# The output bias of sixteen experts: from a one-row matmul to a gated add

### What does this kernel compute?

```python
xn = xf / rms * norm_weight                              # 2048 tokens x 128
probs = softmax(xn @ router_weight.T + router_bias)      # 2048 x 16
_, idx = top_k(logits.T, 128)                            # each expert's 128 tokens
xe = xn[idx]
h = gelu(einsum('ecd,efd->ecf', xe, fc1_weight) + fc1_bias[:, None, :])
y = einsum('ecf,edf->ecd', h, fc2_weight) + fc2_bias[:, None, :]
gates = take_along_axis(probs.T, idx, axis=1)
contrib = (y * gates[:, :, None]).reshape(-1, d)
output = zeros.at[flat_idx].add(contrib)
gate_sums = zeros.at[flat_idx].add(gates)
output = where(gate_sums > 0, output / gate_sums, output)
```

### What does the change do?

The product with the row of ones is taken out. The bias comes from the host already repeated over 128 partitions (1 MB instead of 8 KB, into another part of on-chip memory, at the same place of the SyncE queue but without the wait for `x_route`). In the step `take` GpSimd multiplies the expert's bias by the gates, and in `y` VectorE's scaling of the bank becomes one operation that multiplies by the gate and adds that product. The model's price for `y` goes from 1.5 to 1.1, so `schedule` lays out the order anew.

```diff
-             "take": ("scalar", 0.25, 0.28), "hidden": ("vector", 1.1, 0.69), "y": ("vector", 1.5, 0.5),
+             "take": ("scalar", 0.25, 0.28), "hidden": ("vector", 1.1, 0.69), "y": ("vector", 1.1, 0.5),
...
-        fc2b = xrow[0:1, :, :].rearrange("p a d -> p (a d)")[:, 0:E0 * D]
+        fc2b = rest1[:, 1024:1024 + E0 * D]
+        gated_bias = rest1[:, 3072:3072 + BATCH * D].rearrange("p (i d) -> p i d", d=D)
...
                 elif kind == "candidates":
-                    sp.wait_ge(x_route_ready, 1)
-                    sp.dma_start(fc2b, fc2b_d.rearrange("(o e) d -> o (e d)", o=1)).then_inc(fc2b_in, 16)
+                    sp.dma_start(fc2b, fc2b_d).then_inc(fc2b_in, 16)
...
+                elif kind == "take":
+                    pool.wait_ge(fc2b_in, 16)
+                    pool.wait_ge(taken_in[n % BATCH], 16 * (n // BATCH + 1))
+                    pool.tensor_scalar(gated_bias[:, n % BATCH, :], fc2b[:, D * n:D * (n + 1)],
+                                       taken[:, n % BATCH, D + n:D + n + 1], None, ALU.mult).then_inc(gated_bias_ready, 1)
...
                     dve.tensor_copy(weighted[:, n % 2, D:D + 1], gate)
-                    dve.tensor_scalar(weighted[:, n % 2, 0:D], bank[6][:, 0:D], gate, None, ALU.mult
-                                      ).then_inc(side_read, 1)
+                    dve.wait_ge(gated_bias_ready, n + 1)
+                    dve.scalar_tensor_tensor(weighted[:, n % 2, 0:D], bank[6][:, 0:D], gate, gated_bias[:, n % BATCH, :],
+                                             ALU.mult, ALU.add).then_inc(side_read, 1)
...
                 elif kind == "y":
-                    if n == 0:
-                        pe.wait_ge(fc2b_in, 16)
                     if n % BATCH == 0:
                         pe.wait_ge(gelu0_ready, n // BATCH + 1)
                     pe.wait_ge(fc2_in[n % 2], 16 * (n // 2 + 1))
-                    pe.matmul(out[:, 0:D], ones_row[:, :], fc2b[:, D * n:D * (n + 1)], start=True, stop=False)
                     for a in range(FT):
                         mm = pe.matmul(out[:, 0:D], hidden0[:, n % BATCH, P * a:P * (a + 1)],
-                                       fc2T[:, n % 2, P * a:P * (a + 1)], start=False, stop=(a == FT - 1))
+                                       fc2T[:, n % 2, P * a:P * (a + 1)], start=(a == 0), stop=(a == FT - 1))
...
-            "fc2b": g['L0_ffn_fc2_bias'], "w1": g['L1_ffn_w1'], "w2": g['L1_ffn_w2'], "ws1": g['L1_ffn_ws1'],
+            "fc2b": rows(g['L0_ffn_fc2_bias']), "w1": g['L1_ffn_w1'], "w2": g['L1_ffn_w2'], "ws1": g['L1_ffn_ws1'],
```

More of the change, by code:

```diff
@@ L378, in two_layers @@
         hide_k = sb("hide_k", [P, 2, P], BF16)
-        ones_row = sb("ones_row", [1, P])
         zeros = sb("zeros", [P, ACCW])
@@ L571, in two_layers @@
         fc2b_in = sem("fc2b_in")
+        gated_bias_ready = sem("gated_bias_ready")
         taken_in = [sem(f"taken_in{i}") for i in range(BATCH)]
@@ L827, in _ @@
             inverse_root(rrms[:, :], mean_sq[:, :]).then_inc(rrms_ready, 1)
-            pool.memset(ones_row[:, :], 1.0)
             pool.memset(combine[:, :, :], 1.0)
```

### What does the profiler show before the change?

One profiled execution on the slowest core, in us unless ns is written; L12 is line 12 of the kernel. 1 busy time (PEld: TensorE's weight loads), 2 busy tenths in 40 slices (PEclk: granted clock), 3 DMA queues, 4 the chain that ended last, 5 costly groups with the idle time before them and its releaser, 6 DMA issues.

```text
span 808.0 us, 14598 instructions
## 1 busy us (share of the span) xinstructions
PE 676.2 (84%) x5094; PEld 352.3 (44%) x5094; DVE 602.2 (75%) x1353; ACT 452.6 (56%) x922; POOL 206.0 (25%) x211
## 2 busy tenths in 40 slices
PE   4409779899999969999999997999887898899970
PEld 1108224323232324455554442334334456799970
DVE  7534999999999967878787877778323796888715
ACT  4110005676767647766767675888673365387741
POOL 7900000000000057131222220000000187366770
PEclk9655558999999989999999998899998799699995
DMA  6998520101010100123231312000006011154435
GB/s 153 155 196 184 118 47 1 47 1 48 11 57 1 57 1 3 55 68 67 52 96 41 68 35 59 2 2 1 3 1 206 3 46 53 49 73 63 65 31 159
DMA packets 58946, 48.08 MB, mean 60 GB/s; under 512 B 5753, under 2 KB 52601, under 8 KB 58393
## 3 DMA queue, kind: packets, MB, share of 16 engines
q1 hardware_dynamic: 48122, 37.41, 18.9%
q0 software_dynamic: 10752, 9.73, 8.1%
HBM read 27.92 MB, written 19.00 MB: 58 GB/s over the span
## 4 chain that ended last, share of the span: by engine, by line
PE 48%; DVE 26%; DMA 10%; issue 7%; ACT 4%; POOL 3%; SPq 1%; ACTq 0%; POOLq 0%; DVEq 0%
DVE part_max L1178 14%; PE bank L1663 13%; PE bank L1648 8%; PE bank L1629 6%; DMA acc_d<-arena,add_to 4%; DMA k_d<-arena 3%; PE bank L1580 2%; PE bank L1652 2%; PE bank L1590 2%; PE bank L1762 2%; PE bank L1633 2%; PE bank L1722 2%; ACT arena L987 2%; DMA sums_d<-arena,token_of 2%; POOL acc_d L919 2%
## 5 line engine op out<-in xcount | busy, mean ns | idle before, releaser
L987 ACT ACTIVATE arena<-bank 128x512 f32<-128x512 f32 (+3 forms) x640 | 298.9, 539 | 187.7 <-PE bank L1652 109.5
L1178 DVE TENSOR_REDUCE part_max<-bank 128x1 f32<-128x512 f32 (+3 forms) x640 | 350.9, 602 | 45.3 <-PE bank L1633 21.2
L1629 PE MATMUL bank<-k_stack,q_stack 60*128 60x512 bf16 (+3 forms) x640 | 184.6, 381 | 42.3 <-DVE part_max L1178 21.6
L1648 PE MATMUL bank<-q_stack,k_stack 60*128 60x512 bf16 (+3 forms) x640 | 172.2, 358 | 4.0 <-ACT arena L987 2.6
L1663 PE MATMUL bank<-arena,v_aug 128*32 128x512 f32 (+3 forms) x1280 | 154.4, 555 | 6.3 <-ACT arena L987 5.9
L1629 PEld LDWEIGHTS bank<-k_stack,q_stack 60*128 60x128 bf16 x640 | 49.1, 95 | 157.8 <-DVE part_max L1178 119.9
L1648 PEld LDWEIGHTS bank<-q_stack,k_stack 60*128 60x128 bf16 x640 | 49.7, 95 | 70.4 <-ACT arena L987 59.0
L919 POOL DMA_INDIRECT acc_d<-arena,add_to x39 | 60.8, 1559 | 36.3 <-ACT arena L1067 27.2
L1633 PE MATMUL bank<-hide_q,ident_b 64*128 64x128 bf16 x512 | 68.9, 238 | 0.0
L1652 PE MATMUL bank<-hide_k,ident_b 64*128 64x128 bf16 x512 | 58.3, 222 | 0.0
L899 POOL DMA_INDIRECT sums_d<-arena,token_of x16 | 25.4, 1589 | 121.1 <-DVE arena L1310 107.2
(11 more groups left out here) (269 smaller groups left out, 821.0 us busy)
## 6 DMA issues: line engine op xcount, KB each, us to landing
arena<-in_fc_dram SPq DMA_DIRECT2D x32, 256.0 KB, 2.9
q_stack<-q_d SPq DMA_DIRECT2D x8, 384.0 KB, 7.3
rows_d<-arena SPq DMA_DIRECT2D x3, 890.5 KB, 6.9
lay1b<-rows_d SPq DMA_DIRECT2D x13, 205.5 KB
acc_d<-zeros SPq DMA_DIRECT2D x2, 1088.0 KB, 5.9
q_stack<-in_w_dram SPq DMA_DIRECT2D x1, 2048.0 KB, 9.3
arena<-acc_d SPq DMA_DIRECT2D x8, 256.0 KB, 4.9
q_d<-arena SPq DMA_DIRECT2D x4, 384.0 KB, 7.7
```

Of the source, the lines that this page charges most:

```text
L987: act.activation(probsT[:, n % NP, lo:QC], bank[2 + n % 3][:, lo:QC], ACT.Exp).then_inc(probsT_ready, 1)
L1178: dve.reduce_max(part_max[:, k % 3, j % 2 * (G // 2) + j // 2, a, kc:kc + 1], bank[MAX_BANKS[n % 3]][:, 0:w], AX.X).then_inc(max_read, 1)
L1629: mm = pe.matmul(bank[MAX_BANKS[n % 3]][:, 0:w], q_stack[rows, c, slot, P * a:P * (a + 1)], k_stack[rows, g, QC * kc:QC * kc + w], start=T ...
L1648: mm = pe.matmul(bank[2 + n % 3][:, lo:QC], k_stack[rows, g, P * kt:P * (kt + 1)], q_stack[rows, c, slot, lo:QC], start=True, stop=True)
```

### How long did it take before?

| | |
|---|---|
| time, median of 3 runs | 811.76 us (811.55 to 815.99) |
| the profiled execution: its own time, its span | 809.74 us, 808.0 us |
| mean granted TensorE clock, as a share of full speed | 0.885 |
| busy: TensorE matmul | 676.2 us (84% of the span) |
| busy: TensorE weight load (overlaps the matmuls) | 352.3 us (44%) |
| busy: VectorE | 602.2 us (75%) |
| busy: ScalarE | 452.6 us (56%) |
| busy: GpSimd | 206.0 us (25%) |

### Faster or slower?

The edit saved 1.5% of the run time.

| | before | changed |
|---|---|---|
| median | 812.96 us (811.55 to 815.99) | 801.08 us (797.18 to 804.67) |
| ratio, 95% interval | | 0.9846 (0.9817 to 0.9875) |
| span of the profiled execution | 808.0 us | 795.3 us |

The kernel became faster by 1.5%. Measured a second time, beside two of the experiments, the same kernel took 805.12 us against 812.18 us, a ratio of 0.9892 (0.9837 to 0.9947). Every ratio here is taken from the fast executions alone and is not the quotient of the two medians. So the gain is 1.1 to 1.5%, 9 to 12 us. The profiled execution (797.18 us) is the fastest of the first set, and its trace shows a little more than the typical gain.

What follows compares the result with a forecast made beforehand. The prediction took TensorE as the limit where the change acts: of 7.8 us of bias products, three of four expert groups count, 5.9 us, so 811.8 - 5.9 = 805.9 us; predicted 806 us, range 799.5 to 813.

Steps and rivals of the forecast that it cites:

- TensorE limits, so matmuls taken out count: From 320 to 490 us TensorE is busy 164.5 of 170 us, so nearly every microsecond of matmul removed should come off.
- 7.8 us of matmul, three of four groups count, 5.9 us: 32 bias matmul records, 7.8 us busy, about 0.49 us per expert; three groups of four experts give 5.9 us.
- The last four experts: They end in a scatter chain before the sums at 496.3 us; what this group saves is likely lost in that wait.
- The added work is free: VectorE's scaling stays about 342 ns; GpSimd does sixteen products early, between gathers; the 1 MB load goes well before the first expert.
- The new order as a risk only: The new price for `y` relays the order; counted only as possible loss, through less attention work covering the scatter chain.
- the rival: Gap after 490 us doubles from 5 to 10 us, other waits grow as much: about 815 us; slower by over 1%: 0.07.
- a change within 1%: Whole kernel's time staying within 1% of before: chance 0.64, against 0.29 for faster by over 1%.

### Why was the forecast right, and which step of it was too small?

The forecast was 806 us, a gain of 5.9 us from a median of 811.8 us. The kernel gained 9 to 12 us (ratios of 0.9892 and 0.9846 in two measurements).

**The main cause.** The gain has two parts. One is the work taken out: with the bias product gone and the order of the work left as it was, the kernel took 0.9949 of the time before (0.9914 to 0.9984), about 4 us less. The other is the order that the new price for `y` laid out: with the bias product kept and only the price at 1.1 instead of 1.5, the kernel took 0.9944 (0.9897 to 0.9991). That is about 4.6 us less, but its medians lie only 0.7 us apart, so this size is uncertain. Surer is where the order acts: from the place where TensorE resumes after the sums of the experts' outputs are in, to the end of attention, every trace of the new order took 109.3 to 109.5 us and every trace of the old one 117.0 or 117.1 us, with the bias product or without. Together the two ratios make 0.9893, which the second measurement of the change met (0.9892) and the first exceeded.

**TensorE limits, so matmuls taken out count: right.** In the old order, and at the same granted clock of 0.97, the work without the bias product took 4.1 us less from the start of `y` (the second product) for the first expert to the first scatter of the last four experts (120.2 us instead of 124.4).

**7.8 us of matmul, three of four groups count, 5.9 us: the mechanism was right, the size too large.** The last four experts gained next to nothing, as forecast: their scatters wait for each other to land, and first to last took 12.63 us instead of 12.68. TensorE reached the wait for the sums 5.7 us earlier and resumed 4.8 us earlier, so 0.9 us was lost in that wait. But ahead of the last group the bias products gave 4.1 us and not 5.9 us, about 0.3 us each and not 0.49 us. The two records of a bias product overlap with the product behind it, which starts 0.41 us after them, so their busy times add up to more than TensorE was held. Where the difference between 0.41 and 0.3 us went is not shown.

**The added work is free: right.** VectorE's operation took 343 ns with the third operand and 342 ns without. GpSimd's sixteen products took 608 ns each and lay in its waits. With the bias left out altogether the kernel took 0.9851 of the time before, as with it, and its trace took the same 117.8 us from the first expert's `y` to the first scatter of the last four. The 1 MB load was issued at 192 us and took 9.8 us to land, long before the first expert.

**The new order as a risk only: this step failed.** The forecast let the new order count for nothing in the likeliest case and for a loss in the rival, and so a change within 1% was held for likelier than the gain that came. The loss did not come: TensorE waited 3.48 us for the sums in the changed kernel, 3.25 us before. Instead the stretch behind the sums became 7.6 us shorter, a part of which is attention work moved ahead of the sums. The largest piece that could be named lies some 80 us behind the changed operations: the step that turns the last token chunk for the second layer waited 2.3 us for VectorE, which had row maxima ahead of that chunk's normalisation, and TensorE then ran partly at 1.2 GHz (a granted clock of 0.83 from 565 to 575 us, worth 1.7 us). In the new order the row maxima are done by then. With the new work in the old order and only the normalisation and the turn of that chunk moved behind the last row maximum, the stretch from the sums to the end of attention fell from 117.1 to 112.5 us. About 3 us of that is the wait and the lower clock behind it; the rest is a later stretch at the lower clock that did not come. The ratio went from 0.9949 to 0.9907, with intervals that overlap.

**Luck, not fit.** With the price at 1.2, which describes the remaining 1.15 us of matmul as well as 1.1, the order put those steps ahead of the last row maxima again and the 2.3 us came back. That kernel took 806.10 us (0.9925, 0.9899 to 0.9951) and the change beside it 805.12 us (0.9892, 0.9837 to 0.9947): the times do not separate them, the trace does. Nothing in the change was aimed at that place, and nothing in the forecast saw it.

**What stays open.** Between 0.9893 (the two parts alone) and 0.9846 (the first measurement) lie 0.5%, within the intervals. Whether the parts help each other, or the first set of runs met the lower clock less often, wasn't settled. Not settled either is why the lower clock follows a given wait in one run and not in another. Two traces of the changed kernel itself show a granted clock of 1.00 and of 0.83 from 345 to 365 us, after the same wait of 1.31 us. They lie 6.2 us apart where TensorE resumes after the sums, so ahead of the sums a difference between two single traces says nothing below some microseconds, and the comparison of many runs has to decide. The Trainium skill, in the page "TensorE: Matmul & The Clock Gate", Part 1, says that how many matmuls run at the lower clock at the start of a kernel varies from run to run. These two traces show such a variation in the middle of one.

### What carries over to other kernels?

Where a model lays out a static order, a change of one price reshuffles everything behind it: time the new work in the old order and the old work in the new order before crediting the change. Count a matmul by the distance from its start to the start of the next one in the busy stage, not by the sum of its records, and take that as the most it can give (here 0.41 us, of which about 0.3 us arrived). Leave out those whose consumer waits for something else. When an order seems lucky, look for the wait that is gone, here a step that needs VectorE issued among VectorE's last reductions, and place that step on purpose.

### What did the runs show of the hardware that was not expected?

A wait of TensorE as short as 0.9 us was followed by the lower clock (0.66 over 15 us, from 475 to 490 us, in the old work in the new order), while the same wait in the changed kernel, and its wait of 1.31 us at 350 us, were followed by none. GpSimd's product of 128 x 128 float32 with one scalar per partition took 608 ns, and VectorE's fused multiply and add of the same size from PSUM took 343 ns, as long as the multiplication alone.
